# One-hots of source rows with 126 columns in place of 128 in a graph network kernel

## The edit

The wide one-hots of the counting groups are built and multiplied with HC = P + P % 2 = 126 columns; the slots keep their stride of 128 columns. The matmul writes 126 partitions of PSUM in place of 128. The last stage, which uses the same buffer, keeps 128.

```diff
     HV = 128
+
+    HC = P + P % 2
...
                 for w in range(w0, w1):
-                    last = pe.matmul(ps[:, 4 + i, (w - w0) * KEYS:(w - w0 + 1) * KEYS], HI[:, slot, w, :],
+                    last = pe.matmul(ps[0:HC, 4 + i, (w - w0) * KEYS:(w - w0 + 1) * KEYS], HI[:, slot, w, 0:HC],
                                      KEY[:, slot, w, :], start=True, stop=True)
...
             dve.wait_ge(A_bank, G * 3 + 1)
-            onehot_of(HI[:, G % 2], 0, G, HV)
+            onehot_of(HI[:, G % 2, :, 0:HC], 0, G, HC)
             onehot_of(KEY[:, G % 2], 1, G, KEYS).then_inc(A_hot, 1)
```

## What the kernel has to compute

```python
for l in range(2):
    neigh  = x[row] @ Wn[l] + bn[l]
    logits = x[col] @ Wa[l, :D] + neigh @ Wa[l, D:] + ba[l]
    score  = sigmoid(logits)[:, None]
    agg    = segment_sum(neigh * score, col)
    ssum   = segment_sum(score, col)
    x = layer_norm(gelu(x @ Ws[l] + bs[l] + agg / (ssum + 1e-6)) + x)
x = layernorm(x_in + x)
h = x @ kernel
x = layernorm(x + relu(segment_sum(edge_weight[:, None] * h[src], dst) + bias))
```

## Baseline

| | us |
|---|---|
| median of 3 runs | 900.01 (899.57 to 901.93) |
| the profiled execution | 897.92 |
| its span | 896.0 |
| VectorE busy | 755.9 (84%) |
| TensorE matmul busy | 725.4 (81%) |
| TensorE weight load busy | 621.8 (69%) |
| ScalarE busy | 550.5 (61%) |

### Its profile

The page is one execution under the profiler, slowest core; times in us unless marked ns, Lnnn a source line. Parts: engine busy times, 40 slices in busy tenths (PEclk is TensorE's granted clock), DMA queues, the critical chain, the costliest instruction groups (busy, mean ns, idle before and its releaser), DMA issues.

```text
span 896.0 us, 21214 instructions
## 1 busy us (share of the span) xinstructions
PE 725.4 (81%) x8662; PEld 621.8 (69%) x8662; DVE 755.9 (84%) x1140; ACT 550.5 (61%) x981; POOL 86.0 (10%) x82
## 2 busy tenths in 40 slices
PE   2246488877788679999889995699999999999992
PEld 2234488777678679989879885677677777777761
DVE  2359899999999987776797879989999999999945
ACT  0206766786767767686877784475565565555544
POOL 1367100010000000000021101100000000000003
PEclk9867599999999999999999997799999999999996
DMA  3331000000000001000000000000000000000002
GB/s 115 124 96 27 10 1 1 2 1 1 1 2 2 1 4 55 15 1 1 2 1 1 2 1 1 1 3 1 3 2 0 0 0 0 0 0 1 2 1 75
DMA packets 15230, 12.56 MB, mean 14 GB/s; under 512 B 2488, under 2 KB 13889, under 8 KB 15028
## 3 DMA queue, kind: packets, MB, share of 16 engines
q1 hardware_dynamic: 11847, 8.65, 3.1%
q0 software_dynamic: 2080, 1.69, 0.8%
q10 hardware_dynamic: 1226, 1.13, 0.4%
HBM read 9.03 MB, written 2.40 MB: 13 GB/s over the span
## 4 chain that ended last, share of the span: by engine, by line
PE 41%; DVE 36%; ACT 7%; SPq 6%; issue 6%; POOL 2%; DMA 1%; DVEq 0%; ACTq 0%
DVE hot L1140 15%; PE ps L762 14%; PE ps L626 11%; DVE score_bufs L1157 10%; PE ps L742 7%; PE ps L751 5%; SPq L511 2%; DVE nb L1300 2%; PE ps L605 2%; ACT score_bufs L924 2%; DVE stats L1204 1%; POOL rstd L539 1%; ACT xs L936 1%; SPq L506 1%; ACT L924 1%
## 5 line engine op out<-in xcount | busy, mean ns | idle before, releaser
L626 PE MATMUL ps<-nb,score_bufs 125*125 125x129 f32 x2500 | 316.7, 281 | 65.7 <-DVE score_bufs L1157 64.2
L626 PEld LDWEIGHTS ps<-nb,score_bufs 125*125 125x125 f32 x2500 | 293.9, 191 | 82.7 <-DVE score_bufs L1157 70.1
L1140 DVE TENSOR_TENSOR hot<-edge_pairs,iota 128x3200 f16<-128x3200 bf16 (+1 forms) x252 | 319.2, 1311 | 17.0 <-PE ps L605 10.3
L924 ACT ACTIVATE score_bufs<-ab,nb 125x625 f32<-125x625 f32 x250 | 197.8, 819 | 49.6 <-PE ps L626 48.9
L1157 DVE TENSOR_TENSOR score_bufs<-score_bufs,arena 125x625 f32<-125x625 f32 x250 | 194.0, 802 | 37.1 <-ACT score_bufs L924 36.4
L762 PE MATMUL ps<-arena,hcur 125*128 125x500 f32 (+1 forms) x350 | 146.4, 544 | 0.2 <-ACT arena L1003 0.2
L1003 ACT COPY arena<-ps 125x500 f32<-125x500 f32 (+1 forms) x175 | 85.9, 537 | 82.6 <-PE ps L751 82.1
L910 ACT CAST arena<-ps 125x450 uint8<-125x450 f32 x189 | 84.6, 528 | 65.4 <-PE ps L605 65.3
L995 ACT ACTIVATE arena<-ps 125x450 f32<-125x450 f32 x189 | 90.0, 527 | 55.0 <-PE ps L742 54.5
L742 PEld LDWEIGHTS ps<-nb,hot 128*128 128x128 f16 x3150 | 94.9, 97 | 27.8 <-issue 17.0
L742 PE MATMUL ps<-nb,hot 128*128 128x50 f16 x3150 | 97.9, 186 | 18.0 <-DVE nb L1300 11.7
(11 more groups left out here) (126 smaller groups left out, 406.2 us busy)
## 6 DMA issues: line engine op xcount, KB each, us to landing
so<-in_x_dram SPq DMA_DIRECT2D x1, 1562.5 KB
xs<-in_x_dram SPq DMA_DIRECT2D x1, 1562.5 KB
out_dram<-so SPq DMA_DIRECT2D x6, 250.0 KB
hot<-in_x_dram SPq DMA_DIRECT2D x1, 1250.0 KB
arena<-in_dst_dram SPq DMA_DIRECT2D x1, 390.6 KB
arena<-in_src_dram SPq DMA_DIRECT2D x1, 390.6 KB
arena<-in_edge_weight_dram SPq DMA_DIRECT2D x1, 390.6 KB
edge_numbers<-arena ACTq DMA_DIRECT2D x1, 390.6 KB
```

The lines of the kernel that those rows point to most:

```text
L626: last = pe.matmul(ps[0:P, SUM_BANK[c] + k // 3, (k % 3) * (D + 1):(k % 3 + 1) * (D + 1)], SC[n % RING][:, k * P:(k + 1) * P], nbl[:, r, 0 ...
L924: nc.scalar.activation(SC[n % RING], ab[:, j * JC:(j + 1) * JC], ACT.Sigmoid, bias=NB[l][:, r, B:B + 1]).then_inc(B_s, 1)
L1140: return nc.vector.tensor_tensor(to.rearrange("q w (v u) -> q w v u", u=2), at.rearrange("q (w u) -> q w u", u=2).unsqueeze(2).to_broadcas ...
```

## Forecast, written ahead of the run

VectorE was taken to set the pace in the counting groups. Of 44 us more TensorE work a fifth, 9 us, was exposed, less VectorE's 1.6: plus 7, giving 907 us, range 897.8 to 918.

## Timing with the edit

Change in run time: +3.9%.

The kernel after takes 935.92 us (median, 932.88 to 938.39) against 900.62 us before in the same comparison: 1.039 times as long, 95% interval 1.0355 to 1.0424, or 35.3 us slower. The profiled execution took 938.39 us, its span 936.6 us. It is the longest of its four, and the profile of the kernel before (897.92 us) lies 2.7 us under the median it is compared with here, so the two spans differ by 40.6 us where the medians differ by 35.3. In the kernel after, the counting matmul has moved from L605 to L607, the attention matmul from L626 to L628, and the one-hot build from L1140 to L1142.

The account below looks back on a forecast made before the run.

Parts of the forecast that it names:

- The direction and the slow load: Counting matmuls: loads of 126 columns lose the 32 ns pace of 128, so the kernel gets slower, chance 0.63.
- The pair's price: Counting matmuls: a load and its matmul at 126 columns take some 60 ns, so a group needs 1.5 us, not 0.80.
- VectorE's gain: Wide one-hot build: 50 fewer elements save 26 ns a group, 1.6 us over 63 groups, nearly all on the path.
- the added TensorE work: Counting matmuls: the longer loads of 126 columns add 44 us of TensorE work over 63 groups.
- a fifth as exposed: Counting groups: of the 44 us more TensorE work, a fifth lengthens the kernel, 9 us.
- 122 us of the 130 between 130 and 260 us: About 29 groups: TensorE's work grows from 102 to 122 us of 130, level with VectorE, exposing part of the pieces between.

## Looking back

### Why the prediction was wrong

The prediction was 907 us with a range up to 918; the kernel took 935.92, 35.3 us more than before. **The main cause of the outcome is the counting matmul's weight load: with 126 columns in place of 128 a load and its matmul take 63 ns in place of 32 at the high clock, and 112 in place of 50 at the low one.** The build left at 128 and only the matmul's operand cut to 126 gave the whole cost, 940.6 us (the median of two runs, 934.0 and 947.2); the build cut and the operand left at 128 gave 897.0 us, 2.9 us faster than the kernel beside it. The operand sets the load's columns and the PSUM partitions written at once; the shortest load grew from 95 to 136 ns and the shortest matmul only from 183 to 187, which points to the load.

- *The direction and the slow load* were right. I expected 126 columns to lose the 32 ns of a pair. No row of the kernel before had 126 columns, so that was a guess; the traces show it: 0.80 us for 25 pairs of 128 columns, 32 ns a pair, and 1.57 us for 25 of 126, 63 ns a pair, both at a granted clock of 1.00. Why two columns fewer make a pair longer, and at which widths it happens, is not shown: the f16 loads of these runs have 128 columns or 126.
- *The pair's price*, an estimate of 60 ns taken as half of an f32 pair, was close at the high clock: 63 ns, 1.57 us a group where 1.5 was said. That the half-size type halves the price was a guess that no run tests, so the closeness may be luck.
- *VectorE's gain*, 26 ns a group, was 26 ns with the build alone narrower (1818 to 1792), and there it shows as a faster kernel (ratio 0.9967, 0.9953 to 0.9980). In the change itself it was 20 ns, and far outweighed, since VectorE waits 41.4 us for the slots of its one-hots where it waited 10.3.
- *The term that failed first is the added TensorE work: "over 63 groups that is 44 us".* It measured 75.2 us. Of that, 63 x 0.77 = 48.5 us are the slow loads at the high clock, near the 44 forecast. 16.5 us are groups wholly or partly at the low clock (122.4 us less 63 x 1.57, less the 57.4 - 63 x 0.80 = 7.0 us by which the kernel before had the same), and 10.2 us are attention matmuls that the change does not touch, whose mean rose from 281 to 287 ns with a lower granted clock (0.86 in place of 0.94 from the end of the first 13 groups to the last one). I priced every group at the high clock, though the profile before showed 0.70 from 60 to 130 us. There a slow load costs most: at the low level 25 pairs of 128 took 1.25 us and those of 126 take 2.81. In the stretch of the 13 first groups a group at the low level then takes TensorE longer than VectorE's builds of 2.5 us, and the counting matmuls make up 54% of the chain of waits there, where they made up 15%; slow loads in these groups alone cost 9.6 us.
- *The second failed step is the share: "a fifth as exposed".* It was about a half: 40.6 us of span for 75.2 us of work, or 47% by the 35.3 us between the medians. With every second load at 126 it was 43% (13.5 us of span for 31.2; by the medians 36%), and with each counting matmul issued twice at 128 columns 40% (15.9 us of span for 39.5; by the medians 35%). The run with each matmul twice adds about the 44 us that I had meant, and cost 13.9 us: with the work sized rightly for a steady clock, the fifth alone would have made the forecast some 5 us too small. Neither step alone makes the miss: 75.2 us with a fifth exposed would have given 913 us, and 13.9 us for the work that I had meant 914, both inside the range. I had compared each engine's sum of work with the length of a stretch, 122 us of the 130 between 130 and 260 us. But VectorE's next build waits for TensorE's group two before, and TensorE's step waits for VectorE's product, so both idle in turns before either is full: in the kernel after VectorE stood idle 41.4 us for the counting matmuls and TensorE 40.5 us for the product, with TensorE 89% busy and VectorE 84% from 112.1 to 371.7 us.

Whether the low clock is a cost of its own, beyond the TensorE time that it adds, is open. Each counting matmul issued three times at 128 columns added nearly the same work to these two groups of matmuls (72.6 us; over all of TensorE 67.3 against the change's 73.3) at a mean clock of 0.96, and cost 31.6 us in time, 31.9 in span; the change, at 0.91, costs 35.3 and 40.6. So most of the cost needs nothing but the TensorE time. The rest, 4 to 9 us, goes along with the lower clock and with somewhat more work; the intervals of the two ratios overlap (1.0317 to 1.0382 and 1.0355 to 1.0424), and it is not shown to be made by the clock.

### What to carry to other kernels

Cutting unused columns from a stationary operand (what TensorE loads as weights, here f16 one-hots) cost far more here than it saved: build fewer columns if that helps the engine that builds, but load all 128 (with the unused columns set to zero once), which here turned 35 us lost into 3 us gained. Price TensorE work at the clock that the row of that stretch shows, and again for the unchanged matmuls beside it. Where two engines hand each other buffers in turns, idle time of the less busy one is no free store: here a third to a half of the work put into it was exposed, long before it was full.

### What the runs showed of the hardware that was not expected

- The slow load lost more at the low clock than the fast one: 25 pairs with loads of 128 columns took 0.80 and 1.25 us at the two levels, 25 with loads of 126 columns 1.57 and 2.81 us.
- Two stretches with like busy times of TensorE had unlike granted clocks. In the stretch of the 13 first groups TensorE was busy 39.7 of 46.2 us with loads of 126 and had 0.61; it was busy 37.4 of 45.0 us with each matmul three times on loads of 128, and had 0.87. The mean clocks of whole executions stand in the same order, though neighbours overlap: 0.895 to 0.921 with loads of 126, 0.922 to 0.937 with every second load at 126, 0.929 to 0.944 in the kernel before, 0.939 to 0.949 with each matmul twice on loads of 128, and 0.953 to 0.962 with each three times.
- Taking turns between slow and fast loads showed no cost of its own: with every second load at 126 a group took 1.18 us at the high level (granted clock 1.00), about what 13 fast and 12 slow pairs add up to (1.17 us).
